# The context product of a gate layer at even times only, with a third weight, and even tokens ahead of odd ones

## The diff under test

With context h[t] = alpha h[t-1] + y[t], the context's product at an odd time is alpha times that of the even time before it, plus the context's weight applied to y at the odd time. So the context product is made only for the 256 even times. The product of y uses the old weight at even times, and at odd times a third weight, the sum of the weight of y and that of the context, which is made and split at the start. The context product has a bank of its own; ScalarE copies it to SBUF (for the first two chunks once as it is and once scaled by alpha), and VectorE adds it to the product of y before the tanh. The host lays x out with the even tokens of a tile ahead of the odd ones. What TensorE reads or writes stands in that order; what is scanned stands in time order, so copies and low parts between the two read or write with a stride of two elements. Four buffers now share space: the context's parts and the hidden layer's parts lie in the buffer of the temporal layer's input, h1 is the second trace's buffer, and the modulation row lies in the modulation buffer.

```diff
+HALF = N // 2
+EVEN, ODD = slice(0, N, 2), slice(1, N, 2)
...
+        wboth = sb("wboth", [P, KT, 2, E], F32R)
...
-        cts = sb("cts", [P, KT + 2, 2, N], F32R)
-        h1s = sb("h1s", [P, 2, N], F32R)
+        cts = sb("cts", [P, KT, 2, N], F32R)
+        ctx_even = cts[:, 0:2].rearrange("p a h n -> p (a h n)").rearrange("p (c h n) -> p c h n", c=KT, h=2)
+        h1s = cts[:, 2]
...
-        h1 = sb("h1", [P, N])
-        mod_row = sb("mod_row", [D, N])
+        h1 = tr1
+        mod = sb("mod", [P, D, N])
+        mod_row = mod[0:D, 0]
         mod_low = h1[0:D]
-        mod = sb("mod", [P, D, N])
+        kept = sb("kept", [P, 2, HALF])
...
+        def timed(ap):
+
+            return ap.rearrange("p (s two) -> p two s", two=2)
+
+        def apart(ap):
+
+            return ap.rearrange("p (two s) -> p two s", two=2)
...
-            return KT + c if c < 2 else c - 2
+            return c + 2 if c < 2 else c - 2
+
+        def gate_bank(n, o):
+            return psB[:, LAST_BANK[o]] if isinstance(n, int) and n == TILES - 1 else psA[:, o]
+
+        def ctx_bank(n, o):
+            if isinstance(n, int) and n == 0:
+                return psB[:, o % 2]
+            if isinstance(n, int) and n == TILES - 1:
+                return psB[:, LAST_BANK[o + 1]] if o + 1 < KT else psA[:, 0]
+            return psB[:, KT - 1 - o % 2]
...
-                sp.wait_ge(w_lo, AT_TEMP if i == AT_OUT - 1 else i - SLOTS + 1)
+                if i == AT_OUT - 1:
+                    sp.wait_ge(both_lo, KT)
+                else:
+                    sp.wait_ge(both_sum, i - AT_TEMP + 1)
...
-            def gate_of_y(o):
-                for k in range(KT):
-                    split_mm(psA[:, o], cols(wg, k, o), pair(ys, k), k == 0, False)
-
-            def gate_of_ctx(n, o):
+            def ctx_product(n, o):
                 for i, k in enumerate(CTX_ORDER):
                     if o == 0:
                         need(pe, ctx_lo, n * KT + i + 1)
-                    m = split_mm(psA[:, o], cols(wg, KT + k, o), pair(cts, k), False, i == KT - 1)
+                    m = split_mm(ctx_bank(n, o)[:, :HALF], cols(wg, KT + k, o), pair(ctx_even, k), i == 0, i == KT - 1)
+                m.then_inc(q_mm, 1)
+
+            def even_product(n, o):
+                for k in range(KT):
+                    split_mm(gate_bank(n, o)[:, :HALF], cols(wg, k, o), [ys[:, k, h, :HALF] for h in (HI, LO)],
+                             k == 0, k == KT - 1)
+
+            def odd_product(n, o):
+                for k in range(KT):
+                    m = split_mm(gate_bank(n, o)[:, HALF:], cols(wboth, k, o), [ys[:, k, h, HALF:] for h in (HI, LO)],
+                                 k == 0, k == KT - 1)
                 m.then_inc(g_mm, 1)
 
             def gate_layer(n):
                 for o in range(KT):
+                    if o == 1:
+                        need(pe, mod_sum, n + 1)
+                    if o >= 2:
+                        need(pe, q_kept, n * KT + o - 1)
+                    ctx_product(n, o)
                     need(pe, ln_centred, (n - 1) * KT + o + 1)
-                    gate_of_y(o)
-                    gate_of_ctx(n, o)
+                    even_product(n, o)
+                    odd_product(n, o)
 
             def first_gate_layer():
 
                 weights(AT_G + KT)
-                gate_of_y(0)
-                gate_of_y(1)
+                even_product(0, 0)
+                even_product(0, 1)
                 weights(AT_G + 2 * KT)
-                gate_of_ctx(0, 0)
-                gate_of_ctx(0, 1)
+                pe.wait_ge(soma_done, 1)
+                ctx_product(0, 0)
+                pe.wait_ge(soma_done, 2)
+                ctx_product(0, 1)
+                pe.wait_ge(both_lo, KT)
+                odd_product(0, 0)
+                odd_product(0, 1)
+                pe.wait_ge(q_kept, 1)
+                ctx_product(0, 2)
                 pe.wait_ge(mod_sum, 1)
-                gate_of_y(2)
-                gate_of_ctx(0, 2)
+                even_product(0, 2)
+                odd_product(0, 2)
+                pe.wait_ge(q_kept, 2)
+                ctx_product(0, 3)
                 pe.wait_ge(h1_hi, 1)
-                gate_of_y(3)
-                gate_of_ctx(0, 3)
+                even_product(0, 3)
+                odd_product(0, 3)
 
             def temporal_layer(n, first=False):
...
-                    act.activation(y[:, o], psB[:, o], ACT.Identity, bias=bsubj[:, b, o:o + 1])
+                    act.activation(timed(y[:, o]), apart(psB[:, o]), ACT.Identity, bias=bsubj[:, b, o:o + 1])
                     act.activation(ys[:, o, HI], psB[:, o], ACT.Identity, bias=bsubj[:, b, o:o + 1]).then_inc(y_hi, 1)
...
-                        need(act, g_mm, n * KT)
-                    if i == 2:
                         need(act, t_mm, n * KT)
                     c = CTX_ORDER[i]
-                    act.activation(cts[:, c, HI], tr0[:, c % 2], ACT.Copy).then_inc(ctx_hi, 1)
+                    act.activation(ctx_even[:, c, HI], tr0[:, c % 2, EVEN], ACT.Copy).then_inc(ctx_hi, 1)
+
+            def split_both(k):
+
+                buf, _, _ = staged(AT_G + KT + k)
+                act.wait_ge(both_sum, k + 1)
+                act.activation(wboth[:, k, HI], buf, ACT.Copy).then_inc(both_hi, 1)
+
+            def keep(n, o):
+
+                need(act, q_mm, n * KT + o + 1)
+                product = ctx_bank(n, o)[:, :HALF]
+                if o < 2:
+                    need(act, sg_lo, n * KT)
+                    act.activation(th[:, o, EVEN], product, ACT.Copy)
+                    act.activation(th[:, o, ODD], product, ACT.Identity, scale=decay[:, 0:1]).then_inc(q_kept, 1)
+                else:
+                    need(act, g_sum, n * KT)
+                    act.activation(kept[:, o - 2], product, ACT.Copy).then_inc(q_kept, 1)
+
+            def gate(n, o):
+                need(act, g_sum, n * KT + o + 1)
+                act.activation(th[:, o % 2], th[:, o % 2], ACT.Tanh, bias=half_b[:, V_BG + o:V_BG + o + 1], scale=0.5)\
+                   .then_inc(g_th, 1)
...
             def gates(n, late_x=None):
-                need(act, sg_lo, n * KT)
-                for o in range(KT):
-                    need(act, g_mm, n * KT + o + 1)
-                    if o >= 2:
-                        need(act, blended, n * KT + o - 1)
-                    act.activation(th[:, o % 2], psA[:, o], ACT.Tanh, bias=half_b[:, V_BG + o:V_BG + o + 1], scale=0.5)\
-                       .then_inc(g_th, 1)
-                    if o >= 1:
-                        split_blend(n, o - 1)
-                    if o == 1 and late_x is not None:
-                        split_x(late_x)
+                gate(n, 0)
+                keep(n, 2)
+                gate(n, 1)
+                keep(n, 3)
+                split_blend(n, 0)
+                if late_x is not None:
+                    split_x(late_x)
+                gate(n, 2)
+                split_blend(n, 1)
+                gate(n, 3)
+                split_blend(n, 2)
                 split_blend(n, KT - 1)
...
+            for k in range(KT):
+                split_both(k)
+            act.wait_ge(both_lo, 1)
+            keep(0, 0)
+            keep(0, 1)
...
+            def add_weights(k):
+
+                of_y, _, _ = staged(AT_G + k)
+                of_ctx, _, _ = staged(AT_G + KT + k)
+                dve.wait_ge(w_hi, AT_G + KT + k + 1)
+                dve.tensor_tensor(of_ctx, of_ctx, of_y, ALU.add).then_inc(both_sum, 1)
+
+            def low_both(k):
+                buf, _, _ = staged(AT_G + KT + k)
+                dve.wait_ge(both_hi, k + 1)
+                minus(wboth[:, k, LO], buf, wboth[:, k, HI]).then_inc(both_lo, 1)
+
+            def add_ctx(n, o):
+
+                need(dve, g_mm, n * KT + o + 1)
+                need(dve, q_kept, n * KT + o + 1)
+                bank = gate_bank(n, o)
+                if o < 2:
+                    times = timed(th[:, o])
+                    dve.tensor_tensor(times, apart(bank), times, ALU.add).then_inc(g_sum, 1)
+                else:
+                    need(dve, blended, n * KT + o - 1)
+                    dve.tensor_tensor(th[:, o % 2, EVEN], bank[:, :HALF], kept[:, o - 2], ALU.add)
+                    stt(th[:, o % 2, ODD], kept[:, o - 2], decay[:, 0:1], bank[:, HALF:], ALU.mult, ALU.add)\
+                        .then_inc(g_sum, 1)
...
-                    minus(ys[:, o, LO], y[:, o], ys[:, o, HI]).then_inc(y_lo, 1)
+                    minus(apart(ys[:, o, LO]), timed(y[:, o]), apart(ys[:, o, HI])).then_inc(y_lo, 1)
...
-                    minus(cts[:, c, LO], tr0[:, c % 2], cts[:, c, HI]).then_inc(ctx_lo, 1)
+                    minus(ctx_even[:, c, LO], tr0[:, c % 2, EVEN], ctx_even[:, c, HI]).then_inc(ctx_lo, 1)
...
-                minus(cts[:, tr_slot(c), LO], tr0[:, c % 2], cts[:, tr_slot(c), HI]).then_inc(bl_lo, 1)
```

(125 more changed lines are left out.)

2 lines of the change are left out of this document (1 added, 1 removed).

## The program it belongs to

```python
x = x + subject_layer(x)                      # [2, 2048, 512], one 512x512 weight per batch entry
def causal_ema(b, tau):                       # h[t] = alpha * h[t-1] + b[t]
    ...
ctx    = causal_ema(x, tau_ctx)
wg     = sigmoid(concat([x, ctx], -1) @ Wg.T + bg)       # Wg is 512 x 1024
gated  = x * wg
h1     = gelu(x @ Wn1.T + bn1)
mod    = 0.5 + sigmoid(h1 @ Wn2.T + bn2)                 # two values a token
traces = [causal_ema(gated * mod[..., d], tau[d]) for d in (0, 1)]
temporal = sum(softmax(blend)[d] * traces[d])
gate   = sigmoid(temporal @ Wtemp.T + btemp)
soma   = gelu(x @ Wsoma.T + bsoma)
out    = (soma * gate) @ Wout.T
return x + layernorm(out) * gamma + beta
```

## The kernel as it stood

| What | Before |
|---|---|
| Three timed runs, median | 560.53 us |
| The profiled execution, its own time | 560.62 us |
| Its span | 558.4 us |
| TensorE matmul busy | 553.0 us (99%), 2450 matmuls |
| VectorE busy | 489.2 us (88%) |
| ScalarE busy | 227.2 us (41%) |
| GpSimd busy | 76.8 us (14%) |
| Granted TensorE clock, mean | 0.999 of full speed |

### One profiled run, no edit

One profiled execution on the slowest core, in us unless ns is written; L12 is line 12 of the kernel. 1 busy time (PEld: TensorE's weight loads), 2 busy tenths in 40 slices (PEclk: granted clock), 3 DMA queues, 4 the chain that ended last, 5 costly groups with the idle time before them and its releaser, 6 DMA issues.

```text
span 558.4 us, 7059 instructions
## 1 busy us (share of the span) xinstructions
PE 553.0 (99%) x2450; PEld 458.3 (82%) x2450; DVE 489.2 (88%) x746; ACT 227.2 (41%) x383; POOL 76.8 (14%) x101
## 2 busy tenths in 40 slices
PE   9999999999999999999999999999999999999996
PEld 7888888888888888888888888888888888888885
DVE  6799999898998979899897996979969799699976
ACT  6886544213533135341444115441163421623251
POOL 0000023100240004200052000520005100051002
PEclk9999999999999999999999999999999999999999
DMA  7843120413013400243002240021400311005102
GB/s 239 277 135 87 38 76 0 138 27 102 0 40 113 113 0 0 75 150 98 16 1 90 62 113 1 1 113 38 113 0 0 114 38 39 0 1 151 39 0 75
DMA packets 32634, 37.86 MB, mean 68 GB/s; under 512 B 2770, under 2 KB 19666, under 8 KB 32610
## 3 DMA queue, kind: packets, MB, share of 16 engines
q1 hardware_dynamic: 32178, 37.14, 22.1%
q10 hardware_dynamic: 432, 0.41, 0.2%
HBM read 20.73 MB, written 8.42 MB: 52 GB/s over the span
## 4 chain that ended last, share of the span: by engine, by line
PE 99%; POOLq 0%; ACT 0%; DVE 0%; DVEq 0%; issue 0%; POOL 0%
PE psA L324 15%; PE psA L323 15%; PE psA L325 15%; PE psB L325 12%; PE psB L323 12%; PE psB L324 12%; PE psA L500 5%; PE psA L499 5%; PE psA L503 5%; PE psA L587 1%; PE psB L347 1%; PE psB L348 0%; PE psA L531 0%; PE psB L351 0%; PE psA L528 0%; PE psA L527 0%
## 5 line engine op out<-in xcount | busy, mean ns | idle before, releaser
L913 POOL TENSOR_TENSOR res<-res,beta_b 128x512 f32<-128x512 f32 x28 | 51.3, 1863 | 384.7 <-DVE xs_sgs L956 384.7
L1098 DVE TENSOR_TENSOR_SCAN tr<-decay,tr_last,tr 128x512 f32<-128x512 f32 x64 | 78.5, 1269 | 0.0
L712 ACT ACTIVATE cts<-tr 128x512 fp32r<-128x512 f32 x32 | 20.3, 633 | 97.0 <-DVE tr L1105 96.8
L956 DVE TENSOR_TENSOR cts<-tr,cts 128x512 fp32r<-128x512 f32 x64 | 50.5, 792 | 5.6 <-ACT cts L712 5.6
L1034 DVE TENSOR_TENSOR_SCAN tr<-decay,ctx_last,y 128x512 f32<-128x512 f32 x32 | 53.4, 1709 | 0.0
L737 ACT ACTIVATE th<-psA,half_b 128x512 f32<-128x512 f32 x24 | 16.5, 689 | 80.3 <-PE psA L325 80.3
L953 DVE SCALAR_TENSOR_TENSOR tr<-th,blend,mod 128x512 f32<-128x512 f32 x64 | 45.3, 749 | 1.1
L325 PE MATMUL psB<-xs_sgs,wl 128*128 128x512 f32 x116 | 45.1, 389 | 0.0
L323 PE MATMUL psB<-xs_sgs,wl 128*128 128x512 f32 x116 | 45.1, 389 | 0.0
L324 PE MATMUL psB<-xs_sgs,wl 128*128 128x512 f32 x116 | 45.1, 389 | 0.0
L323 PE MATMUL psB<-ys,wsoma 128*128 128x512 f32 x112 | 43.6, 389 | 0.0
(11 more groups left out here) (211 smaller groups left out, 1263.7 us busy)
## 6 DMA issues: line engine op xcount, KB each, us to landing
res<-normed SPq DMA_DIRECT2D x64, 128.0 KB, 2.7
out<-res SPq DMA_DIRECT2D x31, 256.0 KB, 2.0
xraw<-in_x_t SPq DMA_DIRECT2D x7, 1024.0 KB, 5.4
mod<-mod_rows SPq DMA_DIRECT2D x8, 512.0 KB, 3.4
res<-in_w_g SPq DMA_DIRECT2D x4, 256.0 KB, 4.7
res<-in_w_temp SPq DMA_DIRECT2D x4, 256.0 KB, 3.6
xraw<-in_w_out SPq DMA_DIRECT2D x4, 256.0 KB, 3.6
xraw<-in_w_subj SPq DMA_DIRECT2D x1, 1024.0 KB, 5.3
```

Source lines behind the costliest of these rows:

```text
L712: act.activation(cts[:, tr_slot(c), HI], tr0[:, c % 2], ACT.Copy).then_inc(bl_hi, 1)
L913: pool.tensor_tensor(res[:, j], res[:, j], beta_b[:], ALU.add).then_inc(res_beta, 1)
L956: return dve.tensor_tensor(dst, a, bits(hi), ALU.subtract)
L1098: dve.tensor_tensor_scan(buf, decay[:, 1 + d:2 + d].to_broadcast([P, N]), buf, tr_last[:, d, c:c + 1], ALU.mult, ALU.add).then_inc(trace, 1)
```

## A guess before measuring

TensorE was taken as the bound, with VectorE nearly level after the change. 22 us less over six middle steps, nothing in the first and 1 to 2 in the last: 560.5 less 23.5, about 537 us, range 526 to 550.

## Timing with the edit

Slower: a run takes 4.4% more time than it did.

The changed kernel takes 585.49 us (median of four runs, 581.91 to 587.83) against 560.67 us: a ratio of 1.0438, with a 95% interval of 1.0376 to 1.0499. It is 24.8 us slower. The profiled execution took 583.82 us with a span of 581.7 us.

The account below looks back on a forecast made before the run.

Parts of the forecast that it names:

- counter-case: Stride-two reads and writes at half speed: some 14 VectorE instructions a step 0.55 us longer, kernel about 572 us; slower 0.07.
- TensorE as the bound: Gate layer: TensorE bounds the kernel; 256-column matmuls start 0.11 us apart, so 21.8 us become about 16.3, 5.4 us less.
- VectorE's sum, 62.5 us, "level with TensorE's 63": Each step: VectorE's 61 us plus 3.0 for additions less 1.5 for low parts; 64.5 to 65 us a step.
- The relief that the prediction counted on: VectorE, each step: four context low parts shrink from 0.79 to about 0.42 us, 1.5 us less.
- this round trip: Head of the traces: the gate's tanh lies between two VectorE instructions, about 1 us.
- The first step, "gains nothing": Start: eight more VectorE instructions for the third weight, 5.5 us, which TensorE awaits before the odd products; no gain.
- The last tile, "gains 1 to 2 us": Last step: claimed to get 1 to 2 us shorter.
- The clock: TensorE's matmuls: reckoned at the full clock, with 512-column starts 0.227 us apart and 256-column starts 0.11 us.

## Afterwards

### Why the prediction was wrong

The prediction said 537 us, faster; the kernel takes 585.5 us against 560.7. Its counter-case, slower at 572 us because strided operands run at half speed on VectorE, named a cause that the trace doesn't show either.

**The main cause.** The columns were taken from a stretch of the step that has a list of work on VectorE and ScalarE beside it, and the new work went into that list. In every step (step n runs from tile n's gate layer to that of tile n+1, the first is step 0) this list goes from the low parts of x through the traces to the soma gate, and the output layer can't start before it ends. Before the change, in step 5, TensorE's gate, subject, temporal and hidden layers took 46.24 us beside that list, and VectorE waited 2.48 us near its end. In the changed kernel those four layers need only 41.78 us, but the list takes 44.96 us, and TensorE waits 2.54 us at the head of the output layer. The four additions a step, with the tanh's wait for each of them and two scaled copies of the context product on ScalarE, carry most of what was added: with these left out the kernel took 560.1 us, 25.4 us less. Of step 5's part in that, 3.3 us, 1.7 us are the list and 1.6 us the output layer behind it, which no longer falls to the lower clock. The third weight costs 5 to 7 us more, nearly all at the start: without it the kernel took 578.4 us, and without it and the additions 554.7 us. With fewer columns alone, in the kernel before, it took 542.6 us. Of the 23.3 us lost in the spans 15.5 lie in step 0, where the third weight and what waits behind it start the list late; the other steps gain next to nothing, because the list is the limit there.

These runs give the account, by differences of medians: fewer columns -18.0 us; the copies out of the context banks, the strided accesses, the larger number of short matmuls and the changed order together +12.1 us (554.7 less 542.6); the third weight and the additions +30.8 us (585.5 less 554.7). But for rounding the sum is the 24.8 us measured; the changed kernel's own runs spread over 6 us, so the last term is good to some 3 us. The 12.1 us were not taken apart by a run, and what they are made of stays open; in the traces one sees a gate layer of 17.27 us where the fewer columns alone gave 16.69, ScalarE's copies in front of the tanh and the traces' high parts (waits of 0.92 and 1.01 us of VectorE in a step without the additions), and transposes of 1.14 instead of 1.07 us each.

**TensorE as the bound.** That TensorE bounds the kernel before, with starts 0.227 us apart, holds. The 256-column matmuls start 0.12 us apart in the gate layer, not 0.11 as in the last output layer: 17.28 us for 144 of them and not 16.3. So the gate layer gave 4.5 us a step and not 5.4.

**VectorE's sum, 62.5 us, "level with TensorE's 63".** This step failed: from it came 64.5 to 65 us for a step and 22 us less over steps 1 to 6, and those steps took 5.2 us more than before. Two engines' busy times were set side by side, as if each were free to fill its own time; what the output layer waits for is the end of the list. A cut of some 3 us a step in VectorE's work outside the list (the normalization's scaling on a quarter of the columns) left the kernel at 583.0 us, an interval that overlaps with the changed kernel's; VectorE only waited longer, 23.4 us instead of 11.3, for x. The relief that the prediction counted on, shorter low parts of the context, was 1.1 us a step (0.63 instead of 0.90 us each) and not 1.5, and it lies behind the soma gate's first product, where it doesn't shorten the list. The additions were sized rightly, 0.68 us and 0.42 plus 0.47 us, and the tanh between two VectorE instructions costs 0.79 us at the head and 0.2 us at two of the other chunks. The prediction saw this round trip and that the last trace chunk doesn't move forward with the temporal layer, but added no more than 1.5 to 2 us a step for them; steps 1 to 5 take 67.4 to 71.5 us (68.45 before). Even without the additions and the third weight they take 65.6 us at best and 69.8 us at worst.

**The first step, "gains nothing".** This failed too, and it is two thirds of the measured loss: the step loses 15.5 us (84.00 instead of 68.45 us). The eight instructions of the third weight were counted at 5.5 us, but two things behind them weren't: the modulation row's transfer, which stands in the queue behind the loads that wait for the third weight and lands so late that VectorE is idle for 2.78 us, and the gate's chunks, where each tanh now waits for an addition that comes after the scans of the chunk before. The temporal layer then waits for the last tanh by 6.6 us in one piece. With the third weight left out the step takes 78.24 us, with the additions left out 75.76, with both 70.31.

**The last tile, "gains 1 to 2 us".** It loses 2.6 us, 61.9 instead of 59.3 us from its gate layer to the end. With fewer columns alone it lost 2.5 us too; in the changed kernel TensorE waits there 1.80 us for ScalarE's copy of the context product and 1.98 us for a tanh.

**The clock.** The prediction reckoned at the full clock. Behind waits of TensorE the granted clock fell to its lower level, 1.2 GHz, for some microseconds: in step 5 the output layer waited 2.54 us and then ran as the windows show (length, busy times and counts, then the granted clock, third from the end):

```profile
437.90:440.00 2.10, 2.01 (x6) 1.63 (x7) 2.10 (x7) 1.22 (x4) 0.00 (x0) 0.67 0.00 0
440.00:442.00 2.00, 2.00 (x6) 1.52 (x6) 1.91 (x4) 1.43 (x3) 0.00 (x0) 0.50 0.00 0
442.00:444.00 2.00, 2.00 (x10) 1.66 (x9) 1.54 (x2) 0.90 (x2) 1.35 (x2) 0.99 0.00 0
```

Six matmuls in 2 us instead of ten; from the layer's start to the soma layer's it took 13.08 us, where behind the same wait it took 11.45 us in step 2, with the granted clock at 1.00. So by these two layers a wait of 2.5 us costs up to 4.2 us (2.54 and 1.63), and since the next step starts only behind the output and soma layers, it starts later by as much. The Trainium skill, in "TensorE: Matmul & The Clock Gate", section "HAM oscillation — how this bites in real kernels", describes longer waits than these, for DMA, between groups of matmuls, and after each the next group starts at the lower clock. Here, behind shorter waits, the clock fell in three of the five cases in which the output layer waited, and not in the other two.

**Strided operands.** The low parts of y with a stride of two elements took 0.691 us, as before the change (0.692), and the copies of y on ScalarE 0.737 instead of 0.697 us. The counter-case had 0.55 us more for each of some 14 VectorE instructions.

### What to carry to other kernels

An engine that is busy all the time is not proof that work taken from it comes back: ask which list on another engine runs beside the shortened stretch, and how much that engine waits at its end. Here it was 2.48 us for VectorE and another 1.6 us until TensorE came to the output layer (in step 5 the soma gate's first high part ended at 417.7 us, the layer began at 419.34 us). A change that takes 4.5 us out of the stretch and puts 3 us and a round trip into the list can win little. Where work is added at the start, follow the queue behind it too: a small transfer that stands behind loads with new waits is late by all of them.

### What the runs showed of the hardware that was not expected

Matmuls of 256 columns started 0.12 us apart in the gate layer of both the changed kernel and the kernel before with half the context columns, and 0.11 us apart in the last output layer; half the columns of a 0.227 us matmul are not half the time everywhere. The Trainium skill, in "TensorE: Matmul & The Clock Gate", section "Back-to-back issue gap", has for one matmul by itself a gap of columns over 2.4 plus 2.5 ns, by that page an estimate of 109 ns at 256 columns, and says that in a stream with weight loads both set the distance. The measured distance is longer than that estimate, and what makes it so no run here shows.

The clock's fall is not the same in each execution. The four runs of the changed kernel took 581.91, 583.82, 587.16 and 587.83 us with mean granted clocks of 0.976, 0.971, 0.965 and 0.965, so their spread of nearly 6 us goes with the clock; the kernel before (0.998 to 1.000) stays within 0.43 us in the four runs beside them and within 1.5 us in thirteen later ones. With x split earlier, the output layer of step 5 waited 2.59 us and the clock stayed at 1.00:

```profile
438.00:440.00 2.00, 2.00 (x10) 1.65 (x9) 2.00 (x5) 1.11 (x2) 0.00 (x0) 1.00 0.00 0
```

Why one wait of this length lowers the clock and the next doesn't is left open.
